# Scores of the first two pairs of heads issued among the late projections

### What does this kernel compute?

```python
xn = layer_norm(x, g1, b1)            # context, 512 tokens
ln_lat = layer_norm(latents, g2, b2)  # 256 tokens
q = ln_lat @ Wq
kv = jnp.concatenate([xn, ln_lat], axis=1) @ Wkv
k, v = jnp.split(kv, 2, axis=-1)
...
weight = jnp.einsum('bhld,bhnd->bhln', q * scale, k * scale)
weight = jnp.where(full_mask[:, None, None, :], weight, neg)
weight = jax.nn.softmax(weight.astype(jnp.float32), axis=-1).astype(q.dtype)
out = jnp.einsum('bhln,bhnd->bhld', weight, v)
out = out.transpose(0, 2, 1, 3).reshape(b, l, heads * dim_head)
return out @ Wout
```

### Which lines change?

The late projections are cut into three parts: number 16 with the first queries, four pairs of a key projection and a query projection, and the rest. The scores of step 0 stand ahead of the second part, those of step 1 ahead of the third, and the transposes of step 0 behind it. The late key and value projections use banks 4 and 5 in turn. VectorE and ScalarE get a matching order of copies, bias passes and exponentials.

```diff
+        def proj_order(part):
+            if part == 0:
+                return [("kv", j) for j in range(6)]
+            if part == 1:
+                return [("kv", j) for j in range(6, LATE + 1)] + [("q", 0)]
+            pairs = [(kind, j) for c in range(1, HALF) for kind, j in (("kv", LATE + c), ("q", c))]
+            return pairs[:8] if part == 2 else pairs[8:] + [("kv", j) for j in range(LATE + HALF, len(proj_jobs()))]
+        def proj_bank(j):
+            return j % 6 if j < LATE else 4 + j % 2
...
# TensorE, projections
-                        k = j - 6
+                        k = j - (6 if j < LATE + 2 else 2)
...
# TensorE, attention_pairs
-                pe.wait_ge(s["a0_ev_dve"], since(t, r, "ev_dve") + (nj + 1) // 2)
-                pe.wait_ge(s["a0_ev_act"], since(t, r, "ev_act") + nj // 2)
+                pe.wait_ge(s["a0_ev_dve"], since(t, r, "ev_dve") + LATE // 2)
+                pe.wait_ge(s["a0_ev_act"], since(t, r, "ev_act") + LATE // 2)
...
+                    pe.wait_ge(s["a0_ev_act" if c % 2 else "a0_ev_dve"], since(t, r, "ev_dve") + (LATE + c) // 2 + 1)
...
-                for m in range(pairs + 2):
-                    if m < pairs:
+                scores(0)
+                projections(t, r, 2)
+                scores(1)
+                projections(t, r, 3)
+                pe.wait_ge(s["a0_ev_dve"], since(t, r, "ev_dve") + (nj + 1) // 2)
+                pe.wait_ge(s["a0_ev_act"], since(t, r, "ev_act") + nj // 2)
+                for m in range(1, pairs + 2):
+                    if 2 <= m < pairs:
                         scores(m)
...
# ScalarE, attention_pairs
+                evictions(r, proj_order(2)[0:2])
+                exps(0)
+                evictions(r, proj_order(2)[2:6])
+                exps(1)
+                evictions(r, proj_order(2)[6:8])
+                evictions(r, proj_order(3)[0:4])
+                exps(2)
+                evictions(r, proj_order(3)[4:8])
+                exps(3)
+                evictions(r, proj_order(3)[8:])
...
# VectorE, attention_pairs
+                add_bias(0)
+                add_bias(1)
+                evictions(r, proj_order(2))
+                add_bias(2)
+                add_bias(3)
+                evictions(r, proj_order(3))
```

More of the change, by code:

```diff
@@ L561, in projections @@
                     pe.wait_ge(s["x_done"], before(t, r, "x_done"))
-                for kind, j in proj_order()[:6] if part == 0 else proj_order()[6:]:
+                for kind, j in proj_order(part):
                     if kind == "q":
@@ L573, in projections @@
                     if j >= 6:
-                        k = j - 6
+                        k = j - (6 if j < LATE + 2 else 2)
                         pe.wait_ge(s[t + ("_ev_act" if k % 2 else "_ev_dve")],
                                    since(t, r, "ev_act" if k % 2 else "ev_dve") + k // 2 + 1)
-                    mm(ps[:, j % 6, 0:n], lhsT, rhs, start=True, stop=True).then_inc(s[t + "_proj"], 1)
+                    mm(ps[:, proj_bank(j), 0:n], lhsT, rhs, start=True, stop=True).then_inc(s[t + "_proj"], 1)
             def stacked_projections(t, r, part):
@@ L913, in _, with evictions @@
             f = nc.scalar.activation
+            def evictions(r, jobs):
+                t = "a0"
+                for kind, j in jobs:
+                    if j % 2 == 0:
+                        continue
+                    if kind == "kv":
+                        act.wait_ge(s[t + "_proj"], since(t, r, "proj") + j + 1)
+                        n, _, _, dst = proj_jobs()[j]
+                        nc.scalar.copy(dst, ps[:, proj_bank(j), 0:n]).then_inc(s[t + "_ev_act"], 1)
+                    else:
+                        act.wait_ge(s[t + "_qproj"], since(t, r, "qproj") + j + 1)
+                        nc.scalar.copy(qm[:, j, :], ps[:, 7, 0:S]).then_inc(s[t + "_qm_act"], 1)
             def attention_pairs(r, after):
@@ L1088, in _ @@
                     elif t == "a0":
[L1089 to L1098, removed]
+                        evictions(r, proj_order(0))
+                        evictions(r, proj_order(1))
                         attention_pairs(r, after)
@@ L1174, in ready_context, with evictions @@
                     .then_inc(s["xnT"], 1)
+            def evictions(r, jobs):
+                t = "a0"
+                for kind, j in jobs:
+                    if j % 2:
+                        continue
+                    if kind == "kv":
+                        dve.wait_ge(s[t + "_proj"], since(t, r, "proj") + j + 1)
+                        n, _, _, dst = proj_jobs()[j]
+                        v.tensor_copy(dst, ps[:, proj_bank(j), 0:n]).then_inc(s[t + "_ev_dve"], 1)
+                    else:
+                        dve.wait_ge(s[t + "_qproj"], since(t, r, "qproj") + j + 1)
+                        v.tensor_copy(qm[:, j, :], ps[:, 6, 0:S]).then_inc(s[t + "_qm"], 1)
             def attention_pairs(r, after):
@@ L1338, in start @@
                 if t == "a0":
[L1339 to L1348, removed]
+                    evictions(r, proj_order(part))
                     return
```

### Where does the old version spend its time?

How to read it: one execution, slowest core, us unless ns; L and a number is a source line. 1 busy time by engine, 2 the same in 40 slices (tenths; PEclk the granted TensorE clock), 3 DMA queues, 4 the chain that set the end, 5 groups by cost and what they waited for, 6 DMA issues and landing times. The chain is left out here.

```text
span 1285.5 us, 25501 instructions
## 1 busy us (share of the span) xinstructions
PE 1117.3 (87%) x9480; PEld 837.1 (65%) x9480; DVE 775.9 (60%) x2418; ACT 706.0 (55%) x1402; POOL 130.4 (10%) x241
## 2 busy tenths in 40 slices
PE   4889899999887997989958898999998879978988
PEld 1566577876465894557926665778764558844678
DVE  3586387568665436685236855866686653376842
ACT  1566376348673445675415654763576634466843
POOL 2000000020201202020000000001202112021100
PEclk9999999999998998999979999999999989989999
DMA  5400000021000003001040000000400000030010
GB/s 160 121 2 2 1 2 2 1 76 56 1 1 1 1 1 99 1 1 50 5 116 1 2 2 1 2 2 1 131 2 1 1 1 1 2 98 1 1 50 9
DMA packets 36204, 32.57 MB, mean 25 GB/s; under 512 B 6167, under 2 KB 28398, under 8 KB 35950
## 3 DMA queue, kind: packets, MB, share of 16 engines
q1 hardware_dynamic: 36078, 30.88, 8.2%
HBM read 30.35 MB, written 0.52 MB: 24 GB/s over the span
## 5 line engine op out<-in xcount | busy, mean ns | idle before, releaser
L968 ACT ACTIVATE prob<-prob,negmax 128x512 f32<-128x512 f32 x256 | 179.7, 721 | 36.2 <-DVE negmax L1264 35.1
L1264 DVE CUSTOM_DVE_ANT_0 prob<-ps,bias 128x512 f32<-128x512 f32 x256 | 171.2, 685 | 29.4 <-PE ps L694 26.0
L707 PE MATMUL ps<-ident,prob 128*128 128x128 f32 x1024 | 153.9, 274 | 2.8 <-ACT prob L968 2.7
L1189 DVE CUSTOM_DVE_ANT_0 prob<-ps,bias 128x768 f32<-128x768 f32 x128 | 121.5, 952 | 50.5 <-PE ps L617 50.2
L833 PEld LDWEIGHTS ps<-big,keysT 128*128 128x128 f32 x1184 | 144.6, 192 | 8.2 <-DVE keysT L1476 4.4
L833 PE MATMUL ps<-big,keysT 128*128 128x128 f32 x1184 | 146.6, 276 | 2.8 <-DVE keysT L1476 2.7
L694 PE MATMUL ps<-kst,qst_m 128*128 128x512 f32 x256 | 122.0, 482 | 24.2 <-DVE negmax L1264 19.0
L707 PEld LDWEIGHTS ps<-ident,prob 128*128 128x128 f32 x1024 | 126.4, 141 | 21.8 <-ACT prob L968 6.0
L1065 ACT ACTIVATE keysT<-ps,bup_f 128x256 f32<-128x256 f32 x244 | 102.1, 477 | 57.3 <-PE ps L809 57.0
L926 ACT ACTIVATE prob<-prob,negmax 128x768 f32<-128x768 f32 x128 | 119.9, 937 | 24.1 <-DVE negmax L1189 17.8
L617 PE MATMUL ps<-keysT,qm 64*128 64x512 f32 (+1 forms) x512 | 100.2, 508 | 16.7 <-DVE negmax L1189 11.3
(11 more groups left out here) (191 smaller groups left out, 1709.4 us busy)
## 6 DMA issues: line engine op xcount, KB each, us to landing
big<-in_L_ffn_We_dram SPq DMA_DIRECT2D x4, 1024.0 KB, 7.5
big<-in_L_ffn_W_dram SPq DMA_DIRECT2D x4, 1024.0 KB, 8.2
big<-in_L_ffn_We_dram SPq DMA_DIRECT2D x16, 128.0 KB, 5.1
big<-in_L_ffn_rw_dram SPq DMA_DIRECT2D x2, 1024.0 KB, 5.4
big<-in_L_ffn_sw_dram SPq DMA_DIRECT2D x4, 512.0 KB, 8.2
tok<-in_ctx_dram SPq DMA_DIRECT2D x6, 256.0 KB, 3.3
ctxT<-in_ctxT_dram SPq DMA_DIRECT2D x6, 256.0 KB, 3.9
wkv<-in_L_xattn_Wkv_dram SPq DMA_DIRECT2D x1, 1024.0 KB, 6.9
```

The costliest lines, as they stand in the source:

```text
L707: m = tr(ps[:, turned_bank(u), P * k:P * k + P], prob[:, u % 4, P * k:P * k + P], ident[:])
L968: f(p, p, ACT.Exp, bias=negmax[:, u:u + 1], scale=-1.0).then_inc(s[t + "_exped"], 1)
L1189: v.tensor_tensor_reduce(out=prob[:, u % 4, 0:nk], in0=sc, in1=bias0[:], scale=-scale, scalar=NEVER, op0=ALU.add, op1=ALU.min, accum_out=n ...
L1264: v.tensor_tensor_reduce(out=prob[:, u % 4, 0:nk], in0=sc, in1=bias, scale=-scale, scalar=NEVER, op0=ALU.add, op1=ALU.min, accum_out=negma ...
```

### How long did it take before?

| what | before |
| --- | --- |
| median of 3 (lowest to highest) | 1288.01 us (1287.59 to 1292.42) |
| profiled execution: its time, its span | 1287.26 us, 1285.5 us |
| TensorE matmul busy | 1117.3 us (87%) |
| VectorE busy | 775.9 us (60%) |
| ScalarE busy | 706.0 us (55%) |
| scores of the first attention (line 617), 512 instructions | 100.2 us busy, 16.7 us idle ahead of them |
| bias pass (line 1189), 128 instructions | 121.5 us busy, mean 952 ns |
| exponential (line 926), 128 instructions | 119.9 us busy, mean 937 ns |

### What was expected?

The prediction took TensorE to bound this part, with holes while the pipeline fills. Gains of 1.99 + 0.33 + 0.5 less 0.95 us gave 1.9 us per first attention, 7.5 us in all; slightly reduced, 1281 us, range 1275.5 to 1287.5.

### Faster or slower?

Run time stayed within half a per cent, down by 0.49%.

The kernel became faster by a quarter to a half of a per cent: 1285.96 us median of 20 runs (1277.95 to 1289.57) against 1289.15 us for the kernel before in runs beside it (1287.03 to 1299.29, 20 runs). The medians differ by 3.2 us, the means (1285.2 and 1291.6 us) by 6.4 us, because 7 of the 20 runs before took over 1293 us and none after. In the runs of the kernel before beside the experiments, such times go with a mean granted clock of 0.959 to 0.966, against 0.968 to 0.973 in the others; whether the change itself makes them rarer stays open. The ratio of 0.9951 is that of the means; its 95% interval is 0.993 to 0.9971, which is 3.7 to 9.0 us of 1289.15. The profiled execution took 1286.15 us, its span 1284.4 us.

The account below looks back on a forecast made before the run.

Parts of the forecast that it names:

- The sum of 1.9 us for each first attention: Gain in each of four first attentions: 1.99 + 0.33 + 0.5 - 0.95 us, 7.5 us in all.
- The hole, and what fills it: TensorE's waits while the pipeline fills sum to 3.5 us; late projections fill them, so 1.99 and 0.33 us go.
- The second transposes: Their 1.17 us wait for the copy of the first set shrinks to about 0.65 us without a bias pass ahead.
- The new wait for the last copies: First transposes wait for every projection's copy, the last behind a 0.94 us exponential on ScalarE; charged 0.95 us.
- The change adds no work.: Moving late projections between the scores on TensorE adds no work; the sum holds no cost for it.
- Both early scores: Late projections go into the 1.99 us hole and behind the second scores; one sum of 1.9 us covers both.
- The way to the other side: Copies queue behind bias passes and exponentials; two banks stall TensorE 1 us three times each run; 1292 us; slower by over 0.5%: 0.05.
- It should reach the end.: Nothing downstream of the first attentions waits for anything but this chain, so the 7.5 us should reach the kernel's end.

### Why was the prediction right, and which terms were off?

The kernel takes 0.25% (medians) to 0.5% (means) less time because late projections now fill a wait of 1.99 us in which TensorE stood until VectorE had finished the first two bias passes. With that wait alone put back into the changed kernel, all else kept, TensorE stood 1.90 us at the same place and the kernel took 1294.7 us (1285.96 without the wait), 1.0043 times the kernel before.

The measured 1285.96 us lies in the forecast range of 1275.5 to 1287.5 us, 1.5 us from its upper end and 5 us above the forecast of 1281. The mechanism was right. The sum of 1.9 us for each first attention was too high by about 0.3 us, which is what the moved work costs at its borders and the forecast had put at nothing; two other errors nearly cancelled, a wait charged 0.23 us too high and 0.19 us of waiting for banks that was not charged. Below, "the stretch" is the time from the first late key projection to the third scores, in which each first attention's gain lies.

- **The hole, and what fills it.** The forecast said that the time lies in the pipeline's filling, and that the waits of 1.99 and 0.33 us go. Both waits went, in all four first attentions of the profiled execution.
- **The second transposes.** The forecast had this wait fall from 1.17 to about 0.65 us, since no bias pass stands ahead of the copy any more; it is 0.66 us.
- **The new wait for the last copies.** The forecast charged 0.95 us and blamed an exponential ahead of the last copy on ScalarE. The wait is 0.72 us, and the exponential has no part in it: it starts at 50.73 us and takes 0.94 us, and ScalarE then stands idle for 0.40 us before the copy at 52.15 us, until the projection is done. What the forecast did not charge at this place is 0.19 us for the last two value projections, which wait for their banks (the eight matmuls take 3.79 instead of 3.60 us). Together that is 0.91 us, so the charge of 0.95 us came near by luck. With the last two projections in other banks both went, and the stretch fell by 0.96 us.
- **"The change adds no work."** This is the step that failed, in size: the forecast put the moving of the work at nothing, and it cost 0.56 us in each first attention. The waits of TensorE in the stretch were 0.72 + 1.99 + 1.17 + 0.33 = 4.21 us before and are 0.72 + 0.72 + 0.66 = 2.10 us after, 2.1 us less, but the stretch fell by only 1.55 us (18.79 to 17.24). TensorE is busy 0.56 us more in it. Of that 0.19 us is the waiting for the banks just named, inside a row of matmuls, and the other 0.37 us lies at the borders between scores and projections. After scores the next instruction starts 1.49 us on when a projection follows (39.00 to 40.49), and 1.37 us when transposes follow in the settled loop (58.48 to 59.85); the projection behind scores shows 0.70 us and is followed after 0.54 us instead of 0.43; scores start 0.52 us behind a projection (43.62 to 44.14), also instead of 0.43. There are two borders of the first kind, two of the second and one of the third, 0.55 us together, and 0.18 us come back because fewer rows of matmuls run out into a wait. At a border the weight load starts with its matmul (both at 40.49), while between projections it starts 0.22 us ahead (41.24 and 41.46). The scores use the array in halves of 64 rows, the projections use all 128. The Trainium skill, in "TensorEngine Tiling (Array Packing)", section "Tiling Modes", says that a switch of the tiling mode drains TensorE; the trace agrees, in that each border costs 0.09 to 0.12 us. That the drain is the cause was not tested by itself. So each first attention gained 1.55 us and not the 1.9 of the sum, and the four 6.2 us and not 7.5.
- **Both early scores.** The forecast took the two as one. The first alone does it all: with the second step's scores put behind all projections, the stretch takes 17.15 us against 17.24, and the kernel 1281.73 us (most of the 4.2 us to 1285.96 is scatter of the clock: at a mean clock of 0.973 these runs took 1279.79 and 1281.35 us, those of the whole change 1280.98 and 1281.11). The second early scores save about 0.9 us of waits and bring as much in the wait for the last copy and at the borders.
- **The way to the other side.** In the forecast's strongest rival two banks were to stall TensorE by 1 us three times in each first attention, and the kernel to end at 1292 us. The late keys, issued between queries 0.86 us apart, never waited for a bank; only the last two values did, for 0.19 us together.
- **"It should reach the end."** It does, in the sense that the stages behind keep their times to 0.03 us at equal clock. But how much of it one execution shows depends on where TensorE's clock falls to half: in the profiled one, spells that fell otherwise took back 5.84 of 6.95 us. Over 20 runs of each the gain in the mean is 3.7 to 9.0 us, and the 6.2 us lie in its middle; the medians show 3.2 us of it. The forecast had no term for the clock.

### What carries over to other kernels?

When a pipeline starts, look for TensorE's first long wait on another engine, and for work that must be done anyway and needs other PSUM banks: one such filling took the whole wait here, and a second one earned nothing. Keep the end of the moved work off the banks that the next step needs, or the copies out of them become a new wait (it took 0.96 us off a gain that would have been 2.5 us in each first attention). Where times scatter by more than the effect, compare the stages of two traces, which here agree to 0.03 us where nothing changed, and runs of equal clock.

### What was not expected of the hardware?

A change of 0.5% can vanish in one profiled execution for reasons of the clock alone. The same third attention took 9.28 us in one pass of the loop and 13.08 us in the other, where the granted clock was 0.61, that is, 2.4 GHz for a part and 1.2 GHz for the rest; in both passes TensorE had been idle in steps of 0.3 to 1.5 us ahead of it. The Trainium skill, "TensorE: Matmul & The Clock Gate", Part 1, says that the place of such a transition varies from run to run, because what watches the engine doesn't start with the kernel; the runs fit that, with a mean clock of 0.966 to 0.975 in 20 runs of one kernel, but none shows the reason. Nor does one wait of 1.99 us bring the half clock each time: in the kernel before, a spell at half clock began behind it in one of four first attentions, and with the wait put back in none.
